# Layer 2 of a four-layer kernel: four batch passes become one loop of 64 state steps

**Trace summary.** The page is one execution under the profiler, slowest core; times in us unless marked ns, Lnnn a source line. Parts: engine busy times, 40 slices in busy tenths (PEclk is TensorE's granted clock), DMA queues, the critical chain, the costliest instruction groups (busy, mean ns, idle before and its releaser), DMA issues. The chain is left out here.

```text
span 1635.7 us, 21776 instructions
## 1 busy us (share of the span) xinstructions
PE 1261.6 (77%) x7188; PEld 859.3 (53%) x7188; DVE 1070.3 (65%) x2581; ACT 724.0 (44%) x1526; POOL 599.8 (37%) x597
## 2 busy tenths in 40 slices
PE   1799999998997764666768865976784885888985
PEld 0345564554554653544564652653553554666664
DVE  1266767678786353565556995995997798634444
ACT  0255545544544243333236745653671672343322
POOL 1243344443348533332201441442343244225551
PEclk9999999999999787777787997898797798799998
DMA  8200000000000122430000000000000000001113
GB/s 172 80 1 1 1 1 1 1 1 1 1 6 28 52 78 58 129 116 7 8 1 1 1 0 1 1 0 0 1 0 1 1 1 1 27 14 34 35 34 90
DMA packets 54315, 40.36 MB, mean 25 GB/s; under 512 B 13175, under 2 KB 46685, under 8 KB 54205
## 3 DMA queue, kind: packets, MB, share of 16 engines
q1 hardware_dynamic: 35516, 23.91, 5.0%
q0 software_dynamic: 4544, 9.32, 2.1%
q10 hardware_dynamic: 14146, 5.75, 1.7%
HBM read 25.92 MB, written 13.04 MB: 24 GB/s over the span
## 5 line engine op out<-in xcount | busy, mean ns | idle before, releaser
L762 POOL TENSOR_TENSOR PR<-PR,R 128x256 f32<-128x256 f32 (+3 forms) x128 | 160.9, 1258 | 270.8 <-DVE R L1216 266.0
L1637 POOL TENSOR_TENSOR SA<-SA,H 128x512 f32<-128x512 f32 x64 | 81.6, 1275 | 258.4 <-DVE H L1864 258.4
L1859 DVE TENSOR_TENSOR_SCAN H<-DAS,H 128x512 f32<-128x512 f32 x128 | 174.2, 1399 | 0.0
L415 PEld LDWEIGHTS banks<-we,HH 128*128 128x128 f32 x1024 | 147.3, 214 | 10.3
L415 PE MATMUL banks<-BCR,identR 96*128 96x512 f32 x256 | 110.9, 520 | 53.9 <-DVE H L1864 44.3
L1033 ACT ACTIVATE PR<-banks,NM 128x129 f32<-128x129 f32 (+3 forms) x256 | 132.5, 526 | 43.7 <-DVE NM L1193 42.8
L415 PE MATMUL banks<-we,HH 128*128 128x128 f32 x1024 | 146.4, 297 | 0.0
L415 PEld LDWEIGHTS banks<-PTS,V 128*64 128x64 f32 x1280 | 73.0, 144 | 99.1 <-issue 90.6
L415 PE MATMUL banks<-XNT,we 128*128 128x512 f32 x256 | 120.7, 594 | 0.0
L415 PE MATMUL banks<-PTS,V 128*64 128x128 f32 x1280 | 105.4, 296 | 16.3 <-DVE PTS L1201 9.4
L1201 DVE COPY PTS<-banks 128x128 f32<-128x128 f32 (+3 forms) x128 | 62.2, 486 | 80.9 <-PE banks L903 78.5
(11 more groups left out here) (516 smaller groups left out, 2665.3 us busy)
## 6 DMA issues: line engine op xcount, KB each, us to landing
xsort<-zrow SPq DMA_DIRECT2D x1, 3072.0 KB, 13.1
XS<-xsort SPq DMA_DIRECT2D x12, 256.0 KB, 2.9
ysort<-PTS SPq DMA_DIRECT2D x12, 256.0 KB, 2.2
pj_stage<-in_L_ffn_w_proj SPq DMA_DIRECT2D x1, 2048.0 KB, 9.9
we<-in_L_ffn_we SPq DMA_DIRECT2D x1, 2048.0 KB, 9.6
we<-yrows SPq DMA_DIRECT2D x8, 256.0 KB, 5.0
X<-in_L_attn_resid_pre ACTq DMA_DIRECT2D x4, 256.0 KB, 4.6
xrows<-XN SPq DMA_DIRECT2D x4, 256.0 KB, 2.3
```

Source lines behind the costliest of these rows:

```text
L415: return nc.tensor.matmul(o, l, r, start=start, stop=stop)
L762: nc.gpsimd.tensor_tensor(p, p, R[:, n, :].unsqueeze(2).to_broadcast([P, 2, w]), ALU.mult).then_inc(pn, 1)
L1637: nc.gpsimd.tensor_tensor(Y[m], Y[m], H[:, n % 2, m, :], ALU.add).then_inc(ya, 1)
L1859: nc.vector.tensor_tensor_scan(H[:, n % 2, m, :], DA[:, n % 4, m, :], H[:, n % 2, m, :], 0.0, ALU.mult, ALU.add).then_inc(scn, 1)
```

**Timings so far.**

| what | value |
|---|---|
| median of 3 runs | 1633.1 us (1632.31 to 1635.7) |
| profiled execution, its own time | 1637.49 us |
| span of its profile | 1635.7 us |
| PE (TensorE) busy | 1261.6 us, 77% |
| DVE (VectorE) busy | 1070.3 us, 65% |
| ACT (ScalarE) busy | 724.0 us, 44% |
| POOL (GpSimd) busy | 599.8 us, 37% |
| layer 2 in the span | about 845 to 1388 us |

**Task.**

```python
xz = einsum('bld,ed->ble', x, W_in); x_main, z = split(xz, 2)
x_main = silu(conv3(x_main, conv_w) + conv_b)          # over time, 3 taps, per channel
dbc = einsum('ble,fe->blf', x_main, W_x)               # 64 ranks of dt, 16 B, 16 C
dt = softplus(einsum('blr,er->ble', dbc[..., :64], W_dt) + b_dt)
for t:                                                 # 16 states n, 256 channels e
    h = exp(dt[t] * A) * h + dt[t] * B[t] * x_main[t]
    y[t] = sum_n h * C[t]
y = (y + x_main * D) * silu(z)
attn = layernorm(y @ W_out.T + residual) * gamma + beta
logits = silu(x @ rw1 + rb1) @ rw2 + rb2               # softmax over the 2 best of 8
ffn = x + sum_e w_e * (silu(x @ we1_e + be1_e) @ we2_e + be2_e)
```

**Modification.** One call of `layer2()` runs all batches: 64 steps k = 16 b + n. The two halves of a state are joined in one scan and one input product of 1024 columns (the decay of the second half's first column is set to zero); the C products stay two, come one step later (`outs(k - 1)` behind `scan(k)`), and input products are made two steps ahead, in four buffers. A row is spread by one product, with a selector that has two ones in each column, over a stack of the rounded rows and their rests. The convolution is three accumulated products of TensorE with scaled weights. The work ahead of the next batch's loop and behind the last batch's is cut in pieces, put between steps, and passes through one spare PSUM bank in a fixed order. The two normalizations are applied by ScalarE. GpSimd works out their scales. The diff, cut to its core:

```diff
--- before.py
+++ after.py
@@ -1582,313 +1582,570 @@
                             gate_and_add(link, YC[:, :, :], SA4[:, b + 1, :, :], X4[:, b + 1, :, :], X4[:, b + 1, :, :])
 
 
...
+            front_order = {4: (("xnt",),), 5: (("r1",),), 6: (("logits",),), 7: (("c", 0), ("c", 1)), 8: (("dbc",),),
+                           9: (("dt", 0), ("dt", 1)), 14: (("wT",),)}
...
+            spare_at = {}
+            for k in range(NK):
+                b, n = divmod(k, NS)
+                keys = []
+                if n == 1:
+                    keys.append(("bias", b))
+                if n == 3 and b:
+                    keys.append(("wo", b - 1))
+                if b + 1 < B:
+                    keys += [(key[0], b + 1, *key[1:]) for key in front_order.get(n, ())]
+                if n in (12, 13):
+                    keys.append(("z", b, n - 12))
+                for key in keys:
+                    use(*key)
+                spare_at[k] = keys
...
+                DA = sbr("DA", [P, 4, 2, S], c=c)
+                H = sbr("H", [P, 4, 2, S], c=c)
+                YY = sbr("YY", [P, 2, S], c=c)
                 BCR = sbr("BCR", [96, 2, S], F32R, c=c)
+                SEL = sbr("SEL", [96, 2 * NS], F32R, c=c)
...
+                        sp.dma_start(wrow, bcast(I["L2_attn_conv_w"].rearrange("e a k -> (e a k)"), 768)).then_inc(wr, 16)
...
+                        def add_y(k):
+                            b, n = divmod(k, NS)
+                            if n == 0:
+                                g.wait_ge(m0, read("c", b, 1))
+                                if b:
+                                    g.wait_ge(yz, b)
                             for m in range(2):
-                                g.wait_ge(hc, 2 * n + m + 1)
-                                g.wait_ge(ya, 2 * n + m + 1)
-                                nc.gpsimd.tensor_tensor(Y[m], Y[m], H[:, n % 2, m, :], ALU.add).then_inc(ya, 1)
-                        g.wait_ge(gt, 1)
-                        nc.gpsimd.tensor_tensor(GG, GS, gamma[:, :].unsqueeze(1).to_broadcast([P, T, D]),
-                                                ALU.mult).then_inc(gt, 1)
-                        g.wait_ge(var, 2)
-                        norm_pool(plink, mv[:, :, 1], rstd[:, :]).then_inc(rs, 1)
+                                if n == 0:
+                                    plink(nc.gpsimd.tensor_scalar(YY[:, m, :], XM[:, m, :], Dp[:, m:m + 1], None, ALU.mult))
+                                else:
+                                    g.wait_ge(ya, 2 * k + m - 1)
+                                g.wait_ge(hc, 2 * k + m + 1)
+                                nc.gpsimd.tensor_tensor(YY[:, m, :], YY[:, m, :], H[:, k % 4, m, :], ALU.add).then_inc(ya, 1)
...
+                            elif kind == "c":
+                                m = key[2]
+                                if b == 0 and m == 0:
+                                    pe.wait_ge(wj, 2)
+                                    pe.wait_ge(zd, 1)
+                                for j in range(3):
+                                    last = mm(o, WJ[:, m, j, :], XT[:, b % 2, j:j + S], start=j == 0, stop=j == 2)
...
+                        def hidden(g):
+                            j, i = divmod(g, 4)
+                            b, e = divmod(j, NE)
+                            if g >= 3:
+                                pe.wait_ge(hs, g - 2)
+                            if e == 0 and i == 0:
+                                pe.wait_ge(m0, read("xnt", b))
+                            mm(PS[:, 3 + g % 3, :], we1[:, e, i * P:(i + 1) * P], XT[:, b % 2, 1:S + 1]).then_inc(hp, 1)
+
+                        def chunk(g):
+                            j, i = divmod(g, 4)
+                            e = j % NE
+                            pe.wait_ge(hs, g + 1)
+                            if i == 0 and j >= 2:
+                                pe.wait_ge(ad, j - 1)
+                            for t in range(T):
+                                last = mm(PS[:, 6 + j % 2, t * P:(t + 1) * P], HH[:, i, t * P:(t + 1) * P],
+                                          we2[:, e, i, :], start=i == 0 and t == 0, stop=i == 3 and t == T - 1)
+                            last.then_inc(op_, 1)
...
+                        def b_row(k):
+                            b, n = divmod(k, NS)
+                            if n == 0:
+                                pe.wait_ge(bcr, b + 1)
+                            if k:
+                                pe.wait_ge(bm, k)
+                            else:
+                                pe.wait_ge(sl, 1)
+                                pe.wait_ge(zd, 2)
+                            mm(PS[:, 1, :], SEL[:, n:n + 1].to_broadcast([96, P]), BCR[:, b % 2, :]).then_inc(bp, 1)
+
+                        def c_row(k):
+                            b, n = divmod(k, NS)
+                            if k:
+                                pe.wait_ge(hc, 2 * k)
+                            mm(PS[:, 2, :], SEL[:, NS + n:NS + n + 1].to_broadcast([96, P]), BCR[:, b % 2, :]).then_inc(cp, 1)
...
-                        def rows(n, k, done):
-                            i = 64 + NS * k + n
-                            for part in range(2):
-                                last = mm(PS[:, k, :], identR[0:96, i:i + 1].to_broadcast([96, P]), BCR[:, part, :],
-                                          start=part == 0, stop=part == 1)
-                            last.then_inc(done, 1)
...
+                        for k in range(NK):
+                            for i in range(2):
+                                chunk(2 * k + i)
+                            if k:
+                                c_row(k)
+                            for key in spare_at[k][:1]:
+                                spare(key)
+                            for i in range(2):
+                                if 2 * k + 4 + i < 4 * NE * B:
+                                    hidden(2 * k + 4 + i)
+                            for key in spare_at[k][1:]:
+                                spare(key)
+                            if k + 3 < NK:
+                                b_row(k + 3)
+                        spare(("wo", B - 1))
...
+                        def apply_in(b):
+                            act.wait_ge(rs, b + 1)
+                            for t in range(T):
+                                nc.scalar.activation(XN4[:, b, t, :], X4[:, b, t, :], ACT.Identity, bias=shift[:, t:t + 1],
+                                                     scale=rstd[:, t:t + 1]).then_inc(xn, 1)
...
+                        def hidden(g):
+                            j, i = divmod(g, 4)
+                            act.wait_ge(hp, g + 1)
+                            if j:
+                                act.wait_ge(op_, g - 3)
+                            nc.scalar.activation(HH[:, i, :], PS[:, 3 + g % 3, :], ACT.Silu, bias=be1f[:, j % NE, i:i + 1]).then_inc(hs, 1)
...
+                        def decays(k):
+                            b, n = divmod(k, NS)
+                            if n == 0:
+                                act.wait_ge(dts, b + 1)
+                            if k == 0:
+                                act.wait_ge(wj, 2)
+                                act.wait_ge(zd, 3)
+                            if k >= 4:
+                                act.wait_ge(scn, k - 3)
+                            for m in range(2):
+                                nc.scalar.activation(DA[:, k % 4, m, m:], DT[:, b % 2, m, m:], ACT.Exp,
+                                                     scale=Aneg[:, m, n:n + 1]).then_inc(ex, 1)
...
+                        for k in range(NK):
+                            b, n = divmod(k, NS)
+                            more = b + 1 < B
+                            if n % 2 == 0 and k + 2 < NK:
+                                decays(k + 2)
+                                decays(k + 3)
+                            if n == 7 and more:
+                                x_silu(b + 1, 0)
+                            if n == 9 and more:
+                                dt_parts(b + 1, 0)
+                            if n == 13:
+                                z_silu(b, 0)
+                            if n % 2 and k + 1 < NK:
+                                for i in range(4):
+                                    hidden(2 * k + 2 + i)
+                            if n == 1 and b:
+                                gate(b - 1)
...
+                        def inputs(k):
+                            b, n = divmod(k, NS)
+                            v.wait_ge(bp, k + 1)
+                            v.wait_ge(dtx, b + 1)
+                            if k >= 4:
+                                v.wait_ge(ya, 2 * (k - 3))
+                            nc.vector.tensor_tensor(H[:, k % 4, :, :], DTX[:, b % 2, :, :],
```

(209 more changed lines are left out.)

360 lines of the change are left out of this document (197 added, 163 removed).

**Effect.** Change in run time: -2.2%.

| | before | after |
|---|---|---|
| median, us | 1633.79 (1632.31 to 1635.7) | 1597.63 (1595.59 to 1599.87) |
| ratio, 95% interval | | 0.9778 (0.976 to 0.9797) |
| span of the profile | 1635.7 | 1596.9 |

The kernel is 36 us faster (2.2%). The forecast was 1567 us with a range up to 1602, so the direction and the range held, but the point was 31 us low.

A forecast was written before the change was run, and what follows sets the result against it. VectorE was taken to bound layer 2: 4 x 82 + 3 x 19.5 + 50.5 = 437 us against 538, 101 less; allowing 35 us of stalls left 66 less. Predicted 1567 us, range 1537 to 1602.

The forecast's parts named there:

- three of four changeovers: Between batches in layer 2: the gain, as VectorE's remaining changeover work, about 19.5 us a batch, runs between state steps.
- The state step: Layer 2's loop: gains little, 82 us per batch taken against 84.00; joining halves saves little.
- The collision with GpSimd: VectorE's scans beside GpSimd's additions: every second pair takes 3.08 us in place of 2.32, and the new order leaves that.
- The sum: Layer 2 without stalls: 4 x 82 + 3 x 19.5 + 50.5 = 437 us against 538, 101 less.
- Head and tail: Start and end of layer 2: together one uncovered changeover of 50.5 us, as in the old kernel.
- Stalls: Layer 2, from TensorE's and ScalarE's queues and the spare bank: 35 us allowed, cutting the gain from 101 to 66.
- The forecast's room on TensorE: TensorE per batch: 98.6 us busy, some 16 off by halved row products, about 5 added; near 88 within about 102.
- Steps and pieces: Layer 2's four loops of 82 us plus three times 19.5 us of VectorE's changeover work between steps.
- The 19.5 us: VectorE's changeover work left per batch, after convolution (about 4 us) and normalization (1.1 us) leave VectorE.
- the convolution on TensorE: TensorE's added products for the convolution: about 5 us a batch.

**Why the prediction was right in its direction and 31 us too low.**

**The main cause: batches overlap.** The forecast said that the gain is three of four changeovers (the work between two batches' loops: normalization, projection, convolution, dt, gating, output) run between the state steps of another batch. That is what happened. With everything else of the change kept but one call and a barrier per batch, the kernel took 1665.22 us: slower than the 1633 of before, and 67.6 us slower than the change's 1597.63. In the old kernel VectorE was busy 30.38 of the 50.50 us of a changeover; in the new one that work fills the same queue as the scans. The net gain is 36 us and not 67.6, since the same pieces with the batches apart cost 32 us more than the kernel before.

**The state step gained almost nothing, as forecast.** The forecast took 82 us for a batch's loop, from 84; with the batches apart it measured 82.2, and 84.6 before in the same cut, from the first scan to the end of the last. Two halves joined in one scan of 1024 columns take 2.28 us against 2.32, one input product 1.21 against 1.27. With each row spread by two products again the kernel took 1603.02 us, 5.4 more. With the C products back in the step of their scan it took 1595.14, no change that can be told: VectorE waited 17 us less in the loop and was busy 12 us longer, as more of its scans met GpSimd.

**The collision with GpSimd became rarer in the scans, which the forecast did not expect, and spread to other work.** The forecast said that the new order leaves the collision as it was. A scan that meets GpSimd's additions still takes up to 3.2 us in place of 2.28, but only 17 of 64 do, where 34 of 64 pairs did. Over all scans the time above the shortest one fell from 174.2 - 128 x 1.187 = 22 us to 159.4 - 64 x 2.256 = 15 us. It was 20 us with the C products in their scan's step, and 27 with the batches apart, so the fall comes with the pieces between the steps and not with the reshaped step. And these pieces of the changeover now meet GpSimd as well. The timeline of the router's shares on VectorE, beside that of GpSimd, in the new kernel:

```profile
975.30 1.05 DVE L1999 TENSOR_TENSOR PR<-PR,OH 128x32 f32<-128x32 f32 x1
976.38 0.19 DVE L2000 TENSOR_REDUCE rt<-PR 128x4 f32<-128x32 f32 x1
...
973.80 2.50 POOL L1693 TENSOR_TENSOR YY<-YY,H 128x512 f32<-128x512 f32 x2 [12.48 <-DVE H L2050]
```

A product of 32 columns, 0.18 us when free, lasts until GpSimd ends at 976.3. The input product just ahead of it ran beside GpSimd in its usual 1.21 us; it has one operand in PSUM. The Trainium skill, "SBUF — State Buffer", section "SBUF: two separate sides", calls the port pair that the two engines share an exclusive lock, taken among others by a VectorE operation with two SBUF inputs, and says that the other "fully blocks". This case's rows agree: 1.05 us for the one with two SBUF inputs, 1.21 for the one with a PSUM input, of 32 times as many columns.

**What was sized wrong.** The sum was 437 us for layer 2 and 35 of stalls; 502 was measured. The 437 were four loops of 82 us, three times 19.5 us of changeover work of VectorE between the steps, and one uncovered changeover, as head and tail. Three terms missed:

- *Head and tail, 50.5 us in the sum, 61.4 measured.* The forecast took the old changeover for the new one. But the new head is 40.9 us (34.8 before) and the new tail 20.5 (16.4). That is 11 us; with the batches apart each changeover measured 61.5. The head's 6 us lie ahead of the convolution's result. From there to the first scan both kernels take 19.7 us, but the result is there 21.2 us after the head's start in place of 15.2. All pieces of the head pass through one PSUM bank in a fixed order, and the router's stand first, so the convolution starts 11.3 us after the head's start, where the old projection started 5.1 us after it. Before, then after (start us, us; the wait in brackets):

```profile
858.27 6.39 PE L415 MATMUL banks<-XNT,WinT 128*128 128x512 f32 x8 [0.69 <-ACT XNT L1731]
```

```profile
858.87 2.07 PE L415 MATMUL banks<-XT,rw 128*128 128x512 f32 x2 [0.69 <-ACT XT L1848]
...
863.94 5.49 PE L415 MATMUL banks<-XT,WJ 128*128 128x512 f32 x6 [0.28 <-DVE LG L1989]
```

With two of the three taps left out the head took 3.6 us less. The tail shows other causes. With the C products back in their scan's step it was 18.7 us, 1.9 less. And from VectorE's reading of the output product to the end of its last addition to X it took 8.6 us in place of 6.2; VectorE waits 3.75 of them for ScalarE, which now applies the normalization.
- *Stalls, 35 us allowed, 47.2 measured.* Most of them, 23.0 us of the input products and 10.7 of dt's correction, stand in the steps where convolution, dt and its exponential must get through TensorE, ScalarE and that bank while the loop goes on. Another order of TensorE's queue did not cure them: with the B row put ahead of the pieces in steps 7 and 9, the input products' wait fell from 23.0 to 7.1 us, the correction of dt waited 22.9 in place of 10.7, and the kernel took 1604.85. They are in part the amount of work: with two of the three taps of the convolution left out it took 1581.44, of which 11 us came from the loop. That is 12 us over the allowance. The forecast's room on TensorE was sized too large as well: it let the row products (which spread a B or C row over all partitions), halved in number, take 16 us a batch off TensorE, to near 88. With two products per row put back TensorE was busy 25.6 us longer in the whole loop, 6.4 a batch, and the change leaves it busy 93.9 us a batch.
- *Steps and pieces, 386.5 us in the sum, 440.7 - 47.2 = 393.5 measured.* The 19.5 us in it do not follow from the forecast's own figures: the 30.38 us of VectorE's work in a changeover, less 4 for the convolution and 1.1 for the normalization, are 25.3. Measured, (393.5 - 4 x 82) / 3 = 21.8 are left. No step shown leads to 19.5, so that it came close is in part luck. The collisions of pieces with GpSimd make about that: four kinds of them, three times each, took 0.6 to 0.9 us longer than free (0.19 to 1.04, 0.42 to 1.04, 0.69 to 1.28, 1.22 to 2.08), 8.8 us. One of the four, the conversion from 0.42 to 1.04, has a single SBUF input.

11 + 12 + 7 = 30 of the 31 us.

**The clock.** The forecast's sum gave the convolution on TensorE about 5 us a batch; it took 7.2. In step 7 its first half took 4.43 us at a granted clock of 0.60 and its second, the same products, 2.74 at 1.00. TensorE had stood 2.82 us for VectorE just before. In the head the first half took 5.49 us at 0.50. With that first half moved two steps earlier it took 2.84 us, the input products' waits fell from 23.0 to 12.3 us, and first to last scan took 429.8 us in place of 437.4. The time was 1591.77, with an interval that overlaps the change's. The Trainium skill, "TensorE: Matmul & The Clock Gate", section "What's actually happening", says that the default state is throttled and that activity releases the throttle; the rows agree so far: the clock fell in a loop that leaves TensorE waiting for VectorE, and came back under steady products.

**What stays open.** About 25 us of the waits in the loop are left when the convolution's extra products and dt's correction are set aside (47.2 less 11 and 10.7). A second bank for the pieces, or the convolution ahead of the router, would show how much of them, and of the longer head, is the hand-over through one bank and how much its order; neither was tried, and the kernel uses all its eight banks. That the router's place in the order makes the head longer is read from its chain of waits, not from a run.

**What to carry to other kernels.**

When a loop keeps one engine busy 99% of its time and the stretches between loops keep it busy 60%, the gain is in the stretches: put the next batch's preparation between the steps, and expect little from wider or delayed instructions in the loop. Price the first and the last changeover anew, since an order of pieces that suits the loop can make the chain longer where nothing covers it (61.4 us against 51.2 here). In an in-order queue moving a late piece's neighbour ahead can just move the wait, as it did here (1604.85 us against 1597.63); spread the pieces over more steps (the first half two steps earlier took 7.6 us off the loop), and keep two-input SBUF operations of VectorE away from GpSimd's.

**What the runs showed of the hardware.**

- VectorE's product of 128x32 with both inputs in SBUF took 1.05 us in place of 0.18 when GpSimd's additions were under way; one of 128x1024 with one input in PSUM took 1.21 us beside them, as when free.
- A scan costs by its columns almost alone: 1.187 us for 512, 2.256 us for 1024 (shortest ones), so joining two saves 0.12 us of busy time and less of elapsed time.
- TensorE's granted clock fell to 0.60 behind a stretch of 6.00 us in which it was busy 3.19 and whose last 2.82 us were one wait. Three products of 512 columns, recorded as six, took 4.43 us there, 2.74 at 1.00, and 5.49 at 0.50.
